# Reordering the queues of one attention tile in a two-layer gated cross-attention kernel

## The chip, the cores and the metric

The kernel runs on one core of one Trainium2 chip. The metric is the device time of one execution in microseconds, as the median of several runs; lower is better. The core has a matrix engine (TensorE, PE in the views; its weight loads are PEld), a vector engine (VectorE, DVE), a scalar engine (ScalarE, ACT), a general engine (GpSimd, POOL) and SyncE (SP), which here issues every DMA. Each engine works through its own instruction queue in program order; between engines only semaphores order the work, so an instruction that waits also holds back everything behind it in its queue.

## The reference

Four batches of 1024 rows of width 1024 pass two gated layers, each with a cross-attention part and a feed-forward part:

```
x = x + tanh(g_xattn[0]) * fp8_blockwise_product(layernorm(x), ctx)
x = x + tanh(g_ffn[0])   * ternary_product(int8_quantised(rmsnorm(layernorm(x))), W0)
x = x + tanh(g_xattn[1]) * attention(layernorm(x), ctx, ctx)      # 8 heads of 128 rows, softmax over 1024
x = x + tanh(g_ffn[1])   * moe(layernorm(x), router_w, Wa, Wb)    # 8 experts of rank 128, top 2
```

The int8 scale of the second step is one maximum over the whole tensor, so the first step must end for all rows before the second can begin. The attention of the third step takes a head as 128 rows of the sequence: `qk` has 1024 x 1024 entries for each head, contracted over 128 rows. The arithmetic is kept near float32 by splitting operands into a high and a low float16 part and adding three products (high·high, high·low, low·high).

## The kernel before

The 4096 rows are 32 tiles of 128. A first phase computes step one for all tiles. After one point where all engines meet (`go`), a second phase computes the other three steps, and this is the phase that the change touches. One tile of it is one head of the attention.

In the second phase the tiles are software-pipelined. In its loop step n every engine works on tile n, and also on pieces of tiles n-2 to n+2 that are set between the pieces of tile n by hand. The order of the calls in each engine's loop is the order of its queue. Names that the text uses, all with tile n:

- `scores(n, c)`, c = 0 to 7 (line 1064, its matmuls line 1080): PE, 128 rows of `qk` into one of two PSUM buffers `sc`. It waits until `exp(n, c-2)` has emptied that buffer.
- `row_maxima(n, c)` (VectorE, line 1585), then `exp(n, c)` (ScalarE, lines 864 and 872), then `row_factor(n, c)` (GpSimd, lines 708 and 710, the reciprocal of the row's sum), then `prob_high(n, c)` (ScalarE, line 885), then `prob_low(n, c)` (VectorE, line 1590), then `turn_probs(n, c)` (a DMA transpose, line 503). Chunk c of the softmax goes through these six in this order, each on another engine than the one before.
- `values(n, h)`, h = 0, 1 (PE, lines 1101 to 1103) takes four turned chunks each; `finish_x3(n, h)` (VectorE, line 1600) adds its result and `stats_x3` takes the row statistics (ending in line 1608). Both halves use one PSUM bank. `values(n-1, 1)` stands in step n.
- For the experts of tile n-1: `ln_factors` (GpSimd, 675 to 679), `rows_full`, `rows_high` (ScalarE, 909, 914), `rows_low` (VectorE, 1612), `turn_rows` (DMA, 510), `row_norm` (GpSimd, 697 to 704), `router` and `hidden(n-1, h)` (PE), `route` (VectorE, 1624 to 1639, twelve tiny instructions), `router_exp` (ScalarE), `weigh_hidden` (VectorE, 1647), `hidden_high` (ScalarE, 924), `hidden_low` (GpSimd, 694), `turn_hidden` (DMA, 516).
- For tile n-2: `output` (PE), `finish_x4` (VectorE, 1660), `store_out` (DMA).
- For tile n+1: `ternary` (PE, 1118), `finish_x2` (VectorE, 1558 and after), `query_full`, `query_high` (ScalarE, 890, 895), `query_low` (GpSimd, 683), `key_high` (ScalarE, 808), `key_low` (VectorE, 1580). For tile n+2: `quantise_full` (VectorE, 1437 and 1443) and `quantise_round` (VectorE, 1552), `load_k`, `load_x1`, `turn_quantised` (DMA).

PE's order in a step is: scores 0, ternary, scores 1, first half of output 0, values(n-1, 1), scores 2, second half of output 0, scores 3, output 1, scores 4, scores 5, router, hidden 0, scores 6, half of hidden 1, scores 7, the other half, values(n, 0). These are 208 matmuls of 512 columns and 16 small ones.

## Time and profile before

| | |
|---|---|
| median of 3 runs (lowest, highest) | 1982.26 us (1982.2, 1985.46) |
| the profiled execution: its own time, its span | 1985.46 us, 1983.7 us |
| PE busy | 1851.1 us, 93% |
| DVE, ACT, POOL busy | 1559.9, 1264.0, 846.4 us |
| mean granted TensorE clock | 0.986 |
| DMA share over the span, in 16 engines | 0.81 |

The span is the time from the first to the last instruction of the profiled execution. The second phase begins some 470 us into it and fills the rest. In that phase PE is busy for 97 to 100 us of every 100 until 1900 us.

### The profile page before, as it was taken

To read this page: it belongs to the slowest core of one execution; us is meant where nothing else is said; L and a number is where in the kernel's file an instruction comes from. 1 tells how busy PE (TensorE), PEld (TensorE's weight loads), DVE (VectorE), ACT (ScalarE), POOL (GpSimd) and SP (SyncE) were. 2 spreads that over 40 slices of the span, in tenths; PEclk is the share of its full clock that TensorE was granted. 3 is DMA by queue.
4 is the path that set the end of the run, shared out by engine and by line. 5 is a ranking of instruction groups with operands and counts; after the bars stand their busy time and mean duration, and the time that the engine had idled before them with its cause. 6 is when DMAs were issued, how large, how long until landed. Compare 5 with 4: busy or idle time off the path is not lost.

```text
span 1983.7 us, 26460 instructions
## 1 busy us (share of the span) xinstructions
PE 1851.1 (93%) x8968; PEld 838.5 (42%) x8968; DVE 1559.9 (79%) x2386; ACT 1264.0 (64%) x2045; POOL 846.4 (43%) x1100
## 2 busy tenths in 40 slices
PE   1699999996699999999999999999999999999998
PEld 0244444442244444444444444444444444444443
DVE  8899999888877777777777777777777777777662
ACT  4798999675656665666665665656656665666650
POOL 3555565333344443444444443443444444444420
PEclk9999999998799999999999999999999999999998
DMA  9587777797888888878888888888888888888772
GB/s 210 160 207 201 225 199 189 190 210 221 159 151 170 169 178 170 168 154 166 170 163 174 165 171 169 170 174 169 160 162 169 164 170 167 165 172 168 152 143 54
DMA packets 923975, 340.50 MB, mean 172 GB/s; under 512 B 849728, under 2 KB 898880, under 8 KB 923840
## 3 DMA queue, kind: packets, MB, share of 16 engines
q1 hardware_dynamic: 923840, 338.81, 80.9%
q8 instruction: 71, 1.16, 0.2%
q14 instruction: 64, 0.52, 0.1%
HBM read 93.36 MB, written 33.55 MB: 64 GB/s over the span
## 4 chain that ended last, share of the span: by engine, by line
PE 73%; issue 4%; DVE 2%; POOL 2%; DMA 1%; ACT 1%; SPq 0%; POOLq 0%; DVEq 0%
PE sc L1080 16%; PE accs L1060 11%; PE accs L1062 11%; PE accs L1061 11%; PE accs L1101 6%; PE accs L1118 6%; PE accs L1102 6%; PE accs L1103 6%; POOL slot L599 1%; DMA slot<-slot 1%; POOL slot L592 1%; PE accs L1129 0%; DMA wb_lo<-in_L_ffn_Wa 0%; DVE tiny L1585 0%; PE accs L1131 0%
## 5 line engine op out<-in xcount | busy, mean ns | idle before, releaser
L1590 DVE SCALAR_TENSOR_TENSOR slot<-arena,tiny,slot 128x1024 f16<-128x1024 f32 x256 | 346.4, 1353 | 169.1 <-ACT slot L885 165.6
L885 ACT ACTIVATE slot<-arena,tiny 128x1024 f16<-128x1024 f32 x256 | 290.9, 1145 | 251.8 <-POOL tiny L710 247.0
L1080 PE MATMUL sc<-arena,slot 128*128 128x512 f16 x1536 | 375.8, 383 | 19.7 <-ACT arena L872 17.3
L708 POOL TENSOR_SCALAR tiny<-tiny 128x1 f32<-128x1 f32 x256 | 117.4, 459 | 519.1 <-ACT arena L872 519.1
L1585 DVE TENSOR_REDUCE tiny<-sc 128x1 f32<-128x1024 f32 x256 | 311.7, 1218 | 20.0 <-PE sc L1080 20.0
L872 ACT ACTIVATE arena<-sc,tiny,head_tab 128x1024 f32<-128x1024 f32 x256 | 308.4, 1205 | 8.6
L1080 PEld LDWEIGHTS sc<-arena,slot 128*128 128x128 f16 x1536 | 147.9, 98 | 211.8 <-ACT arena L872 32.2
L710 POOL TENSOR_TENSOR tiny<-tiny,neg_one 128x1 f32<-128x1 f32 x256 | 224.7, 878 | 21.3
L1101 PE MATMUL accs<-probs,arena 128*128 128x512 f16 x512 | 196.1, 383 | 12.3 <-issue 10.8
L864 ACT ACTIVATE tiny<-tiny,head_tab 128x1 f32<-128x1 f32 x256 | 74.3, 290 | 207.3 <-DVE tiny L1585 207.3
L1060 PE MATMUL accs<-wb_hi,slot 128*128 128x512 f16 x512 | 194.1, 379 | 2.7 <-DMA slot<-slot 2.7
L1102 PE MATMUL accs<-probs,arena 128*128 128x512 f16 x512 | 195.9, 383 | 0.0
L1103 PE MATMUL accs<-probs,arena 128*128 128x512 f16 x512 | 195.8, 382 | 0.0
L1061 PE MATMUL accs<-wa_both,slot 128*128 128x512 f16 x512 | 195.5, 382 | 0.0
L1060 PE MATMUL accs<-wa_both,slot 128*128 128x512 f16 x512 | 195.5, 382 | 0.0
L1062 PE MATMUL accs<-wa_both,slot 128*128 128x512 f16 x512 | 195.5, 382 | 0.0
L1061 PE MATMUL accs<-wb_lo,slot 128*128 128x512 f16 x512 | 194.0, 379 | 0.0
L1062 PE MATMUL accs<-wb_hi,slot 128*128 128x512 f16 x512 | 194.0, 379 | 0.0
L1019 PE MATMUL sc<-probs,slot 128*128 128x512 f16 x768 | 171.2, 382 | 7.9 <-DVE arena L1357 7.9
L1019 PE MATMUL sc<-wa_both,slot 128*128 128x512 f16 x768 | 171.9, 380 | 0.0
L694 POOL TENSOR_TENSOR slot<-slot 128x512 f16<-128x512 f32 x62 | 71.9, 1159 | 217.5 <-ACT slot L924 217.5
L1118 PE MATMUL accs<-tern,slot 128*128 128x512 f16 x512 | 117.3, 383 | 5.8 <-DMA slot<-slot 5.8
(214 smaller groups left out, 2907.3 us busy)
## 6 DMA issues: line engine op xcount, KB each, us to landing
arena<-in_x SPq DMA_DIRECT2D x32, 512.0 KB, 4.0
x_scratch<-arena SPq DMA_DIRECT2D x32, 512.0 KB, 3.7
slot<-x_scratch SPq DMA_DIRECT2D x32, 512.0 KB, 3.3
slot<-in_ctx SPq DMA_DIRECT2D x32, 512.0 KB, 4.2
out<-arena SPq DMA_DIRECT2D x31, 512.0 KB, 3.6
slot<-in_L_ffn_Wa SPq DMA_DIRECT2D x12, 512.0 KB, 4.5
slot<-in_L_ffn_Wb SPq DMA_DIRECT2D x9, 512.0 KB, 5.2
wb_hi<-in_ctx SPq DMA_DIRECT2D x64, 64.0 KB, 2.3
```

Of the source, the lines that this page charges most:

```text
L872: act.activation(chunk_buffers(n, c)[0], sc[:, c % 2, :], ACT.Exp, bias=nbias[c % 2][:], scale=head_tab[:, n, 1:2], accum_out=rsum[c % 4][ ...
L885: act.activation(high, full, ACT.Identity, scale=rinv[c % 4][:]).then_inc(s_ph.sem, 1)
L1019: mm = pe.matmul(sc[:, j % 2, h * HALF:(h + 1) * HALF], lhs[:, cols], rhs[:, k, h * HALF:(h + 1) * HALF], start=start, stop=stop)
L1060: pe.matmul(accs[:, a, :], lhs_hi, r_hi[:, k, cols], start=k == 0, stop=False)
L1061: pe.matmul(accs[:, a, :], lhs_hi, r_lo[:, k, cols], start=False, stop=False)
L1062: mm = pe.matmul(accs[:, a, :], lhs_lo, r_hi[:, k, cols], start=False, stop=k == KB - 1)
L1080: mm = pe.matmul(sc[:, c % 2, h * HALF:(h + 1) * HALF], q[i][:, c * P:(c + 1) * P], k[j][:, h * HALF:(h + 1) * HALF], start=start, stop=stop)
L1101: pe.matmul(accs[:, ACC_V, :], v[0][:, cols], PT[:, h, j, :], start=j == 0, stop=False)
L1102: pe.matmul(accs[:, ACC_V, :], v[0][:, cols], PT[:, h, KB + j, :], start=False, stop=False)
L1103: mm = pe.matmul(accs[:, ACC_V, :], v[1][:, cols], PT[:, h, j, :], start=False, stop=j == KB - 1)
L1585: dve.tensor_reduce(nmx[c % 2][:], sc[:, c % 2, :], AX.X, ALU.max, negate=True).then_inc(s_mx.sem, 1)
L1590: dve.scalar_tensor_tensor(out=low, in0=full, scalar=rinv[c % 4][:], in1=high, op0=ALU.mult, op1=ALU.subtract).then_inc(s_pl.sem, 1)
```

## The change

Only the order of calls in the second phase's loops changes, on all five queues. No instruction is added, removed or given another size, and every semaphore wait keeps its meaning. In the queue of SP `turn_keys(n)` moves from behind `turn_probs(n, 3)` to the front, `load_k` and `load_x1` change places around `turn_probs(n, 1)`, and `store_out` moves up. On PE the first half of `hidden(n-1, 1)` goes ahead of `scores(n, 6)` and the second half ahead of `scores(n, 7)`. On DVE, ACT and POOL the pieces for the other tiles get other places between the chunks.

```diff
@@ SP
                 if cur:
+                    turn_keys(n)
                     turn_probs(n, 0)
-                if quant:
+                if is_x(n + 2) and n >= -1:
+                    load_k(n + 2)
+                if cur:
+                    turn_probs(n, 1)
+                if is_x(n + 2) and n >= 1:
                     load_x1(n + 2)
-                if cur:
-                    turn_probs(n, 1)
                 if prev:
                     turn_rows(n - 1)
-                if quant:
-                    load_k(n + 2)
                 if cur:
                     turn_probs(n, 2)
                     turn_probs(n, 3)
-                    turn_keys(n)
+                if before and n - 2 < TILES - 1:
+                    store_out(n - 2)
                 if quant:
                     turn_quantised(n + 2)
...
@@ POOL
                 if cur:
                     row_factor(n, 0)
+                if nxt:
+                    ln_factors(n + 1, l3_st, l3_p, mv3, a3_, rs3, nb3)
+                if cur:
                     row_factor(n, 1)
                 if nxt:
-                    ln_factors(n + 1, l3_st, l3_p, mv3, a3_, rs3, nb3)
+                    query_low(n + 1)
                 if prev:
                     ln_factors(n - 1, l4_st, l4_p, mv4, a4, rs4, nb4)
                 if cur:
                     row_factor(n, 2)
-                if nxt:
-                    query_low(n + 1)
-                if cur:
-                    row_factor(n, 3)
                 if prev:
                     row_norm(n - 1)
                 if cur:
+                    row_factor(n, 3)
                     row_factor(n, 4)
-                    row_factor(n, 5)
                 if prev and cur:
                     hidden_low(n - 1, 0)
                 if cur:
+                    row_factor(n, 5)
                     row_factor(n, 6)
...
@@ ACT
                     exp(n, 1)
+                if nxt:
+                    query_full(n + 1)
+                if cur:
                     prob_high(n, 1)
                 if nxt:
-                    query_full(n + 1)
                     query_high(n + 1)
+                if cur:
+                    exp(n, 2)
                 if prev:
                     rows_full(n - 1)
                     rows_high(n - 1)
                 if cur:
-                    exp(n, 2)
                     prob_high(n, 2)
                     exp(n, 3)
                     prob_high(n, 3)
                     exp(n, 4)
-                    exp(n, 5)
                 if prev:
                     router_exp(n - 1)
                 if cur:
                     prob_high(n, 4)
+                if prev:
+                    hidden_high(n - 1, 0)
+                if cur:
+                    exp(n, 5)
                     prob_high(n, 5)
                     exp(n, 6)
                 if prev:
-                    hidden_high(n - 1, 0)
-                if cur:
+                    hidden_high(n - 1, 1)
+                if cur:
+                    prob_high(n, 6)
                     exp(n, 7)
-                if prev:
-                    hidden_high(n - 1, 1)
-                if cur:
-                    prob_high(n, 6)
                     prob_high(n, 7)
...
@@ PE
                     hidden(n - 1, 0, every)
+                    hidden(n - 1, 1, early)
                 if cur:
                     scores(n, 6)
                 if prev:
-                    hidden(n - 1, 1, early)
+                    hidden(n - 1, 1, late)
                 if cur:
                     scores(n, 7)
-                if prev:
-                    hidden(n - 1, 1, late)
-                if cur:
                     values(n, 0, every)
...
@@ DVE
-                if cur:
-                    row_maxima(n, 1)
                 if nxt:
                     finish_x2(n + 1)
                 if cur:
+                    row_maxima(n, 1)
                     prob_low(n, 0)
                 if nxt:
                     key_low(n + 1)
+                if cur:
+                    prob_low(n, 1)
                 if prev:
                     finish_x3(n - 1, 1)
                     stats_x3(n - 1, 1)
...
                 if quant:
                     quantise_full(n + 2)
                 if cur:
-                    row_maxima(n, 4)
                     prob_low(n, 3)
-                    row_maxima(n, 5)
                 if quant:
                     quantise_round(n + 2)
+                if cur:
+                    row_maxima(n, 4)
...
                 if cur:
+                    row_maxima(n, 5)
                     row_maxima(n, 6)
                     prob_low(n, 5)
-                    row_maxima(n, 7)
                 if prev:
                     weigh_hidden(n - 1, 1)
...
                 if cur:
+                    row_maxima(n, 7)
                     prob_low(n, 6)
```

The queue of VectorE in the middle of a step, before, from `prob_low(n, 2)` on. The names are tiles: slot12 and slot13 hold the probabilities of even and odd chunks, slot5 is the working row of `quantise_full`, slot7 its rounded result, `sc` the scores in PSUM.

```order
L1590 SCALAR_TENSOR_TENSOR slot12<-arena3,tiny,slot12 128x1024
L1437 SCALAR_TENSOR_TENSOR slot5<-slot0,row_tab,gamma_b 128x1024
L1443 TENSOR_SCALAR slot5<-slot5,row_tab 128x1024
L1585 TENSOR_REDUCE tiny<-sc 128x1
L1590 SCALAR_TENSOR_TENSOR slot13<-arena3,tiny,slot13 128x1024
L1585 TENSOR_REDUCE tiny<-sc 128x1
L1552 TENSOR_SCALAR slot7<-slot5 128x1024
L1660 SCALAR_TENSOR_TENSOR arena3<-accs,tiny,arena3 128x512
```

The same place in the changed kernel, where all lines of this engine have a number that is higher by one:

```order
L1591 SCALAR_TENSOR_TENSOR slot12<-arena3,tiny,slot12 128x1024
L1438 SCALAR_TENSOR_TENSOR slot5<-slot0,row_tab,gamma_b 128x1024
L1444 TENSOR_SCALAR slot5<-slot5,row_tab 128x1024
L1591 SCALAR_TENSOR_TENSOR slot13<-arena3,tiny,slot13 128x1024
L1553 TENSOR_SCALAR slot7<-slot5 128x1024
L1586 TENSOR_REDUCE tiny<-sc 128x1
L1661 SCALAR_TENSOR_TENSOR arena3<-accs,tiny,arena3 128x512
```

The maximum of chunk 4 has moved behind `prob_low(n, 3)` and `quantise_round`, and the maximum of chunk 5 has left this stretch: it now stands behind `route`, `prob_low(n, 4)` and the first `weigh_hidden`.

The queue of ScalarE at the end of a step, before, from `exp(n, 4)` on (864 with 872 is one `exp`, 885 is `prob_high`, 918 `router_exp`, 924 `hidden_high`):

```order
L872 ACTIVATE arena3,tiny<-sc,tiny,head_tab 128x1024
L864 ACTIVATE tiny<-tiny,head_tab 128x1
L872 ACTIVATE arena3,tiny<-sc,tiny,head_tab 128x1024
L918 ACTIVATE tiny<-tiny 128x8
L885 ACTIVATE slot12<-arena3,tiny 128x1024
L885 ACTIVATE slot13<-arena3,tiny 128x1024
L864 ACTIVATE tiny<-tiny,head_tab 128x1
L872 ACTIVATE arena3,tiny<-sc,tiny,head_tab 128x1024
L924 CAST slot10<-slot6 128x512
L864 ACTIVATE tiny<-tiny,head_tab 128x1
L872 ACTIVATE arena3,tiny<-sc,tiny,head_tab 128x1024
L924 CAST slot10<-slot6 128x512
```

The same place in the changed kernel:

```order
L872 ACTIVATE arena3,tiny<-sc,tiny,head_tab 128x1024
L918 ACTIVATE tiny<-tiny 128x8
L885 ACTIVATE slot12<-arena3,tiny 128x1024
L924 CAST slot10<-slot6 128x512
L864 ACTIVATE tiny<-tiny,head_tab 128x1
L872 ACTIVATE arena3,tiny<-sc,tiny,head_tab 128x1024
L885 ACTIVATE slot13<-arena3,tiny 128x1024
L864 ACTIVATE tiny<-tiny,head_tab 128x1
L872 ACTIVATE arena3,tiny<-sc,tiny,head_tab 128x1024
L924 CAST slot10<-slot6 128x512
L885 ACTIVATE slot12<-arena3,tiny 128x1024
L864 ACTIVATE tiny<-tiny,head_tab 128x1
```

Before, an `exp` stood ahead of the `prob_high` of the chunk before it; now `exp` and `prob_high` alternate chunk by chunk.

## Rows read from the trace of the kernel before

**Rows 1.** Chain that ended last: start us, us, engine, tile, line, count (scores 4, 5)
```profile
586.01 2.67 PE sc L1080 x12
631.38 2.67 PE sc L1080 x12
...
1909.47 2.67 PE sc L1080 x12
```

**Rows 2.** Timeline of PE, first matmul of values(n-1, 1): start us, us, [idle before]
```profile
1208.46 0.38 PE L1101 MATMUL accs<-probs,arena 128*128 128x512 f16 x1 [0.23 <-issue]
```

**Rows 3.** Timeline of DVE, one step and the start of the next
```profile
1201.56 1.28 DVE L1590 SCALAR_TENSOR_TENSOR slot<-arena,tiny,slot 128x1024 f16<-128x1024 f32 x1 [1.96 <-ACT slot L885]
...
1203.42 1.21 DVE L1585 TENSOR_REDUCE tiny<-sc 128x1 f32<-128x1024 f32 x1
...
1205.68 1.23 DVE L1585 TENSOR_REDUCE tiny<-sc 128x1 f32<-128x1024 f32 x1 [0.45 <-PE sc L1080]
1206.82 1.28 DVE L1558 SCALAR_TENSOR_TENSOR slot<-accs,tiny,slot 128x1024 f32<-128x1024 f32 x1
...
1209.58 1.23 DVE L1590 SCALAR_TENSOR_TENSOR slot<-arena,tiny,slot 128x1024 f16<-128x1024 f32 x1
1210.73 1.28 DVE L1580 SCALAR_TENSOR_TENSOR arena<-slot,head_tab,arena 128x1024 f16<-128x1024 f32 x1
...
1225.72 1.27 DVE L1437 SCALAR_TENSOR_TENSOR slot<-slot,row_tab,gamma_b 128x1024 f32<-128x1024 f32 x1
1227.03 0.75 DVE L1443 TENSOR_SCALAR slot<-slot,row_tab 128x1024 f32<-128x1024 f32 x1
...
1231.37 0.68 DVE L1552 TENSOR_SCALAR slot<-slot 128x1024 f16<-128x1024 f32 x1
...
1235.49 1.28 DVE L1590 SCALAR_TENSOR_TENSOR slot<-arena,tiny,slot 128x1024 f16<-128x1024 f32 x1
1236.69 0.69 DVE L1647 TENSOR_TENSOR slot<-accs,tiny 128x512 f32<-128x512 f32 x1
...
1247.33 1.28 DVE L1590 SCALAR_TENSOR_TENSOR slot<-arena,tiny,slot 128x1024 f16<-128x1024 f32 x1 [1.96 <-ACT slot L885]
```

**Rows 4.** Timeline of ACT, same step
```profile
1204.67 0.29 ACT L864 ACTIVATE tiny<-tiny,head_tab 128x1 f32<-128x1 f32 x1 [3.15 <-DVE tiny L1585]
...
1206.19 1.14 ACT L808 ACTIVATE arena<-slot,head_tab 128x1024 f16<-128x1024 f32 x1
1207.29 1.15 ACT L885 ACTIVATE slot<-arena,tiny 128x1024 f16<-128x1024 f32 x1
...
1217.81 1.24 ACT L909 ACTIVATE slot<-arena,tiny 128x1024 f32<-128x1024 f32 x1 [1.66 <-POOL tiny L679]
1219.08 1.04 ACT L914 CAST slot<-slot 128x1024 f16<-128x1024 f32 x1
1220.03 0.29 ACT L864 ACTIVATE tiny<-tiny,head_tab 128x1 f32<-128x1 f32 x1
...
1246.15 1.15 ACT L885 ACTIVATE slot<-arena,tiny 128x1024 f16<-128x1024 f32 x1 [2.10 <-POOL tiny L710]
```

**Rows 5.** Timeline of POOL, same step
```profile
1206.68 0.57 POOL L710 TENSOR_TENSOR tiny<-tiny,neg_one 128x1 f32<-128x1 f32 x1
...
1210.97 1.46 POOL L710 TENSOR_TENSOR tiny<-tiny,neg_one 128x1 f32<-128x1 f32 x1
...
1225.97 1.85 POOL L710 TENSOR_TENSOR tiny<-tiny,neg_one 128x1 f32<-128x1 f32 x1
```

**Rows 6.** Chain that ended last, in step 1 of the phase
```profile
527.78 0.76 DVE arena L1600
...
529.30 0.22 DVE tiny L1608
...
531.75 1.25 ACT slot L909
...
533.97 0.30 ACT tiny L864
```

More of the change, by code:

```diff
@@ L537, in _ @@
                 if cur:
+                    turn_keys(n)
                     turn_probs(n, 0)
-                if quant:
-                    load_x1(n + 2)
+                if is_x(n + 2) and n >= -1:
+                    load_k(n + 2)
                 if cur:
                     turn_probs(n, 1)
+                if is_x(n + 2) and n >= 1:
+                    load_x1(n + 2)
                 if prev:
                     turn_rows(n - 1)
-                if quant:
-                    load_k(n + 2)
                 if cur:
@@ L555, in _ @@
                     turn_probs(n, 5)
-                if before and n - 2 < TILES - 1:
-                    store_out(n - 2)
                 if prev and cur:
@@ L967, in _ @@
                     prob_high(n, 4)
-                    prob_high(n, 5)
-                    exp(n, 6)
                 if prev:
@@ L972, in _ @@
                 if cur:
-                    exp(n, 7)
+                    exp(n, 5)
+                    prob_high(n, 5)
+                    exp(n, 6)
                 if prev:
@@ L977, in _ @@
                     prob_high(n, 6)
+                    exp(n, 7)
                     prob_high(n, 7)
@@ L1709, in _ @@
                 if cur:
-                    prob_low(n, 1)
                     row_maxima(n, 2)
+                if before:
+                    finish_x4(n - 2, 0)
+                if cur:
+                    row_maxima(n, 3)
+                if n == 1:
+                    output_low(4)
                 if prev:
                     rows_low(n - 1)
-                if cur:
-                    row_maxima(n, 3)
-                if before:
-                    finish_x4(n - 2, 0)
-                if n == 1:
-                    output_low(4)
                 if cur:
```

## The prediction

> **What bounds the kernel now.** I read the page's busy table first: PE is busy for 93% of the span, far ahead of the others, so the first question is whether it has any idle time left to win in the phase that changes. The chain that ended last answers it. The pair scores 4, scores 5 comes once a step, and it is on that chain in every step: from 586.01 to 1909.47 us there are 29 steps, 45.64 us each in the mean, and the shortest take 45.37 us (586.01 to 631.38) [rows 1]. In such a step the rows on the chain are matmuls back to back, so 45.37 us is what 208 matmuls and the router cost. Only (45.64 - 45.37) x 29 = 8 us can be won in the whole steady stretch. What takes it away is a wait of PE at one place: the first matmul of values(n-1, 1), which needs chunk 7 of the softmax turned [rows 2].
>
> That place matters, because it shows that a second loop is almost as long as PE's: the loop over the softmax chunks on VectorE, ScalarE and GpSimd. To see it, take the timelines of these three over one step and follow chunk 7. prob_low(n-1, 7) starts at 1201.56 and its successor at 1247.33, 45.77 us later [rows 3]; values(n-1, 1) begins at 1208.46, 6.9 us after that start, a little late [rows 2]. So before, two loops of nearly equal length run beside each other. PE's matmuls are the same after the change and PE can't get quicker than 45.37. The question is the length of the other loop.
>
> **The change part by part.** PE: scores 6 and 7 come 12 matmuls later in the step. At the pitch of the page's step (45.37 us over 208 large matmuls, 0.22 us each) that is 2.6 us. Nothing is added, so PE's own floor stays. But values(n-1, 1) keeps its place, so the time from scores 7 to it, in which chunk 7 must go through six stations, shrinks by 2.6 us. In exchange hidden 1 ends 1.3 us sooner. Cost by itself: none, as long as the softmax loop keeps up.
>
> The softmax loop, worked out anew from the rows. I set prob_low(n-1, 7) to start at 0. The prices, all start to start:
> - VectorE from prob_low 7 up to the start of prob_low 0: 8.02 us with a wait of 0.45 inside, so 7.57 of work; a maximum is 1.14 (1205.68 to 1206.82); prob_low is 1.15 to 1.20 before its successor starts [rows 3].
> - maximum to exp: 1.25 (1203.42 to 1204.67) [rows 3, 4].
> - exp to prob_high of the same chunk when nothing is in the way: 2.62 (1204.67 to 1207.29, with the reciprocal at 1206.68 for 0.57) [rows 4, 5].
> - exp to the next ScalarE instruction 1.52; prob_high or key_high to the next 1.10; rows_full to rows_high 1.27; rows_high to the next 0.95 [rows 4].
> - prob_high to prob_low: 1.18 (1246.15 to 1247.33) [rows 3, 4].
> - finish_x3 through its statistics: 1.52 and 0.22 (527.78, 529.30), some 1.7 [rows 6].
> - quantise_full 2.0 (1225.72 to 1227.78), quantise_round 0.6, weigh_hidden 0.65; quantise_round through finish_x4 and route to prob_low 4: 4.12 (1231.37 to 1235.49) [rows 3].
>
> The new order then gives: finish_x2 goes ahead of maximum 1, the work up to prob_low 0 is the same, so maximum 1 starts at 6.43, exp 1 at 7.68. prob_high 1 could start at 10.4 (behind query_full). prob_low 1 now stands ahead of finish_x3(n-1, 1), so it is on the way: with prob_high 1 at 10.8 (why, below) prob_low 1 is at 12.0, finish_x3 13.2, maximum 2 14.9, exp 2 16.15. values(n-1, 1) has ended by then (6.9 + 24 x 0.22 + 0.2 = 12.4), so PE isn't waited for. rows_full and rows_high now stand between exp 2 and prob_high 2: 17.67, 18.94, prob_high 2 at 19.9, exp 3 at 21.0. prob_low 2 is at 21.1, quantise_full from 22.3 to 24.3. prob_high 3 could start at 23.6; with 24.4 (below) prob_low 3 is at 25.6, quantise_round 26.8, maximum 4 27.4, exp 4 28.65, prob_high 4 31.3, prob_low 4 32.45 (route, at 26.8 + 4.12 + 1.14 = 32.05, is just hidden beside it). Then weigh_hidden 33.65, and only now maximum 5 at 34.3 and exp 5 at 35.55. From here the chunks go strictly one behind the other on ScalarE, 2.62 + 1.10 = 3.72 each, because exp 6 stands behind prob_high 5 and exp 7 behind prob_high 6: exp 6 39.3, exp 7 43.0, prob_high 7 45.6, prob_low 7 of the next step at 46.8. Before, exp 5 stood ahead of prob_high 4 and exp 7 ahead of prob_high 6, and these waits lay beside each other.
>
> **The two blocked reciprocals.** GpSimd's reciprocal (line 710) takes 0.57 us at 1206.68, and 1.46 us at 1210.97 and 1.85 us at 1225.97 [rows 5]. At 1210.97 VectorE runs key_low (1210.73 for 1.28), at 1225.97 it runs quantise_full (1225.72 for 1.27, then 1227.03 for 0.75) [rows 3]; the slow ones end when these end, or up to 0.4 us later. In the new order row_factor 1 is due at 9.4, inside key_low (8.7 to 10.0), so prob_high 1 moves from 10.4 to 10.8; row_factor 3 is due at 22.7, inside quantise_full (22.3 to 24.3), so prob_high 3 moves from 23.6 to 24.4. Together 1.15 us of the 46.8. From the trace alone the bounds are: no block in the new phase, 45.65, and both with the 0.4 us on top, 47.6. I take 46.7, nearer to the blocked rows, as both reciprocals of this step that fell into key_low and quantise_full came out long, and the new order puts one into each again.
>
> The Trainium skill ("SBUF — State Buffer", section "Who interferes with whom") states that a VectorE instruction with two SBUF inputs contends with a GpSimd instruction that reads SBUF, and that the later one waits for the whole of the other, while tensor_reduce never contends. The rows agree: the long ones lie under scalar_tensor_tensor with both inputs in SBUF, and 1206.68 beside a PSUM-fed one has its 0.57 [rows 3, 5]. By that rule both reciprocals are blocked and the loop is 46.8; without it, 45.65 and the change costs nothing.
>
> **SP and DMA.** turn_keys goes behind turn_probs(n-1, 7), not ahead of it, so chunk 7 isn't later by it; it delays turn_probs(n, 0), which is due only at 8.8 and needed by values(n, 0) much later. load_k now waits for key_low (9.9) in front of turn_probs 1, due at 13.2. store_out waits for finish_x4, at about 29.3, ahead of turn_quantised, wanted a step later, and of turn_probs 4, due at 33.7. Each is 0, bounds 0 to 0.3 a step (no row shows these queues in the new order; a late landing would be one of chunk 5 before prob_high 7). turn_rows: rows_low starts at 20.0 in place of 18.6 (before, 1219.08 + 1.1 = 1220.2 against 1201.56); PE comes to the router 18.6 us after the start of values(n-1, 1), so at 25.5, 5.5 after rows_low: just enough, 0 to 0.5 of delay, and what it costs PE there it doesn't wait for at values.
>
> **Sum.** A step goes to 46.7 from 45.64, +1.06. There are 30 such steps from values(1, 1) to values(31, 1): +32. Less about 1 because the loop starts with some slack in the first of them. In step 1 of the phase, which is bound by the chain finish_x3, rows_full, exp 2, exp 2 no longer waits behind rows_full and rows_high: it would start at 527.78 + 1.7 + 1.25 = 530.7 in place of 533.97, of which exp 3 keeps some 2 us [rows 6] (the other side: 0 if PE gets it from elsewhere). The tail has the same instructions and the same waits; 0. Total +32 - 1 - 2 = +29. The profiled execution took 1985.46 us (1983.7 of span), so it would be 2014; that execution is the slowest of the three shown, and from the median of 1982.26 it is 2011. I say 2010.
>
> **The rivals.** (1) The softmax loop fits under PE: the blocks fall elsewhere or handoffs overlap more than I think, and its length is 45.37 or less. Then the wait at values vanishes, -8, and step 1 gives -2: 1972. For it: my sum without blocks is 45.65, only 0.3 off, and PE has fewer turns from one chunk's work to the next; against it: the strict alternation at the end, 3.72 us for each of three chunks, is no matter of phase. (2) The loop is 45.5 to 45.8, as before: one block in place of two, and the wait at values is what it was: 1978 to 1986. (3) A second wait joins: the DMA of the turned rows, or exp 5 (done 1.71 after 35.55, at 37.3) is late for scores 7, which PE reaches 30.7 us after values(n-1, 1), at 37.6. With 0.3 us of spare that turns into a wait of PE as soon as exp 5 is 0.3 us later; at a loop of 47.6 it is 30 x 1.96 - 3 = +56: 2038. The side on which the change ends is decided at one point: whether prob_low 7 returns after more or less than 45.6 us.
>
> **How the numbers follow.** Forecast (loop 46.2 to 47.2, +14 to +44, 1996 to 2026) 0.58; rival 1 0.17; rival 2 0.16; rival 3 0.09. A measurement here tells about 0.2% (4 us) from nothing. Faster takes rival 1 and a sliver of 2: 0.18; same is the rest of rival 2: 0.14; slower 0.68. The range for 8 in 10 reaches down into rival 1 and up over most of the forecast's own: 1975 to 2026; the forecast's own is 1996 to 2026.
>
> **What would show it.** Right: the pair scores 4, 5 returns every 46.2 to 47.2 us; PE idles about 1 us a step, at values(n-1, 1) and hardly elsewhere; ScalarE's largest wait is for the reciprocal in chunks 5 to 7; VectorE no longer waits for PE at finish_x3(n-1, 1); two reciprocals a step are long. Wrong: steps of 45.4 us with PE idle nowhere; or the wait of PE sits at scores 7 or the router; or prob_high 3 starts within 2.7 us of exp 3.

## The result and the profile after

The reordered kernel is slower: 2031.21 us in the median of four runs (2029.14 to 2034.0), against 1982.23 us of the kernel before on the same chip (1981.37 to 1985.46). The ratio is 1.0244, 95% interval 1.0227 to 1.0262. The forecast was 2010 us with a range of 1975 to 2026. The direction was right, and the size was too small: +28 us forecast, +49 us measured. The time lies outside the range.

The page of the kernel after: span and instructions, the busy table, the engines' shares of the chain that ended last, and two groups on the softmax path (count, then busy us and mean ns of one, then idle before it).

```profile
span 2031.0 us, 26460 instructions
PE 1856.8 (91%) x8968; PEld 838.4 (41%) x8968; DVE 1542.6 (76%) x2386; ACT 1265.5 (62%) x2045; POOL 773.8 (38%) x1100
DVE 21%; ACT 20%; issue 20%; POOL 10%; PE 7%; DMA 5%; SPq 0%; ACTq 0%; DVEq 0%; POOLq 0%
L864 ACT ACTIVATE tiny<-tiny,head_tab 128x1 f32<-128x1 f32 x256 | 73.9, 289 | 338.1 <-DVE tiny L1586 338.0
L710 POOL TENSOR_TENSOR tiny<-tiny,neg_one 128x1 f32<-128x1 f32 x256 | 160.9, 628 | 21.3
```

The instructions are those of before and PE's busy time is 5.7 us longer, so 42 of the 47 us of span are idle time of PE. The chain says whose loop holds it: PE has 7% of it, VectorE, ScalarE and GpSimd together half, where the chain of before ran matmul after matmul through every step [rows 1]. ScalarE's largest wait is now for the maxima (L864, 338 us).

**Where the 47 us are.** I take `finish_x3(n, 1)` as the mark of a tile (line 1600 before, 1601 after) and read its starts from VectorE's timeline.

| stretch | before | after | difference |
|---|---|---|---|
| first mark (tile 0) | 527.78 | 532.00 | +4.2 |
| the step from tile 0 to 1 | 47.91 | 48.51 | +0.6 |
| 28 steps from tile 1 to 29, mean | 45.62 | 47.22 | 28 x 1.60 = +44.7 |
| undisturbed one of these | 45.37 to 45.38 | 46.83 to 46.86 | +1.47 |
| the last two steps | 91.46 | 90.56 | -0.9 |
| from the last mark to the end | 39.1 | 37.8 | -1.3 |

The sum is +47.3, the difference of the two spans. An undisturbed step is the 46.8 us that the prediction had summed. The rest of the growth is in two lines that it had wrong: the mean step stands 0.37 us above the undisturbed one (0.25 before), and the start of the phase loses 4.8 us instead of gaining 2.

**The loop of the softmax, as predicted.** VectorE in one step after (start, us, operation, idle before it). L1591 is prob_low, L1586 a maximum, L1438 and L1444 quantise_full.

```profile
1227.50 1.28 DVE L1591 SCALAR_TENSOR_TENSOR slot<-arena,tiny,slot 128x1024 f16<-128x1024 f32 x1 [4.03 <-ACT slot L885]
1233.85 1.17 DVE L1586 TENSOR_REDUCE tiny<-sc 128x1 f32<-128x1024 f32 x1
...
1249.61 1.28 DVE L1438 SCALAR_TENSOR_TENSOR slot<-slot,row_tab,gamma_b 128x1024 f32<-128x1024 f32 x1
1250.93 0.76 DVE L1444 TENSOR_SCALAR slot<-slot,row_tab 128x1024 f32<-128x1024 f32 x1
1253.32 1.28 DVE L1591 SCALAR_TENSOR_TENSOR slot<-arena,tiny,slot 128x1024 f16<-128x1024 f32 x1 [1.64 <-ACT slot L885]
...
1260.17 1.28 DVE L1591 SCALAR_TENSOR_TENSOR slot<-arena,tiny,slot 128x1024 f16<-128x1024 f32 x1 [0.30 <-ACT slot L885]
1261.37 0.68 DVE L1648 TENSOR_TENSOR slot<-accs,tiny 128x512 f32<-128x512 f32 x1
1261.97 2.35 DVE L1586 TENSOR_REDUCE tiny<-sc 128x1 f32<-128x1024 f32 x2
...
1274.35 1.28 DVE L1591 SCALAR_TENSOR_TENSOR slot<-arena,tiny,slot 128x1024 f16<-128x1024 f32 x1 [2.37 <-ACT slot L885]
```

Counted from prob_low 7 at 1227.50, maximum 1 starts at 6.35 (forecast 6.43), prob_low 3 at 25.8 (25.6), prob_low 4 at 32.7 (32.45), and prob_low 7 comes back at 46.85 (46.8). ScalarE's end of the same step shows the stretch that decides, exp 5 (1263.22) to prob_high 7 (1273.17):

```profile
1256.38 0.29 ACT L864 ACTIVATE tiny<-tiny,head_tab 128x1 f32<-128x1 f32 x1 [3.09 <-DVE tiny L1586]
...
1262.09 0.62 ACT L924 CAST slot<-slot 128x512 f16<-128x512 f32 x1 [1.95 <-DVE slot L1648]
1263.22 0.29 ACT L864 ACTIVATE tiny<-tiny,head_tab 128x1 f32<-128x1 f32 x1 [0.52 <-DVE tiny L1586]
...
1266.89 0.28 ACT L864 ACTIVATE tiny<-tiny,head_tab 128x1 f32<-128x1 f32 x1
...
1270.57 0.28 ACT L864 ACTIVATE tiny<-tiny,head_tab 128x1 f32<-128x1 f32 x1
...
1273.17 1.15 ACT L885 ACTIVATE slot<-arena,tiny 128x1024 f16<-128x1024 f32 x1 [1.00 <-POOL tiny L710]
```

Exp 5, 6 and 7 follow each other at 3.67 us. Exp 4 (1256.38) to prob_low 7 is 17.97 us.

**Where PE waits.** The waits of PE over 700 to 1880 us (total, times, longest), and the wait of the step above:

```profile
PE accs L1132 <- DMA slot<-slot: 26.4, 22, 3.0
PE accs L1104 <- issue: 11.1, 11, 1.6
...
1253.01 0.18 PE L1132 MATMUL accs<-rw_hl,slot 128*128 128x16 f16 x1 [1.24 <-DMA slot<-slot]
```

The larger part is at the router (L1132), for the turned rows, and values(n-1, 1) (L1104) has 11 waits in 25 steps. Of the kernel before the same window has 4.6 us in all, at values.

### The profile page after: what moved, and what is told of

It reads as the page before. It is cut to its first block, busy times and chain, and to the rows that moved or that the text cites. A ratio compares the mean times of both kernels' runs of the same rounds, so it can differ in the third digit from the quotient of the medians.

```text
span 2031.0 us, 26460 instructions
## 1 busy us (share of the span) xinstructions
PE 1856.8 (91%) x8968; PEld 838.4 (41%) x8968; DVE 1542.6 (76%) x2386; ACT 1265.5 (62%) x2045; POOL 773.8 (38%) x1100
## 3 DMA queue, kind: packets, MB, share of 16 engines
q8 instruction: 71, 1.16, 0.2%
## 4 chain that ended last, share of the span: by engine, by line
DVE 21%; ACT 20%; issue 20%; POOL 10%; PE 7%; DMA 5%; SPq 0%; ACTq 0%; DVEq 0%; POOLq 0%
ACT slot L885 9%; DVE tiny L1586 7%; ACT arena L872 6%; POOL tiny L710 5%; DVE tiny L1220 4%; POOL tiny L708 4%; DVE slot L1591 3%; DMA probs<-slot 3%; ACT tiny L864 3%; DVE arena L1601 2%; ACT slot L909 2%; DVE slot L1559 2%; DMA slot<-slot 2%; DVE slot L1648 1%; DVE slot L1553 1%
## 5 line engine op out<-in xcount | busy, mean ns | idle before, releaser
L1591 DVE SCALAR_TENSOR_TENSOR slot<-arena,tiny,slot 128x1024 f16<-128x1024 f32 x256 | 328.2, 1282 | 306.0 <-ACT slot L885 305.9
L1083 PE MATMUL sc<-arena,slot 128*128 128x512 f16 x1536 | 371.2, 382 | 19.2 <-ACT arena L872 17.0
L708 POOL TENSOR_SCALAR tiny<-tiny 128x1 f32<-128x1 f32 x256 | 100.1, 391 | 689.8 <-ACT arena L872 689.8
L1586 DVE TENSOR_REDUCE tiny<-sc 128x1 f32<-128x1024 f32 x256 | 306.5, 1207 | 16.5 <-PE sc L1083 15.1
L864 ACT ACTIVATE tiny<-tiny,head_tab 128x1 f32<-128x1 f32 x256 | 73.9, 289 | 338.1 <-DVE tiny L1586 338.0
L1083 PEld LDWEIGHTS sc<-arena,slot 128*128 128x128 f16 x1536 | 150.1, 98 | 204.8 <-ACT arena L872 19.5
L1104 PE MATMUL accs<-probs,arena 128*128 128x512 f16 x512 | 196.9, 385 | 23.3 <-issue 21.1
L710 POOL TENSOR_TENSOR tiny<-tiny,neg_one 128x1 f32<-128x1 f32 x256 | 160.9, 628 | 21.3
L1121 PE MATMUL accs<-tern,slot 128*128 128x512 f16 x512 | 117.9, 385 | 5.8 <-DMA slot<-slot 5.8
L694 POOL TENSOR_TENSOR slot<-slot 128x512 f16<-128x512 f32 x62 | 71.7, 1156 | 125.2 <-ACT slot L924 125.2
```

The lines of the kernel that those rows point to most:

```text
L710: pool.tensor_tensor(rinv[c % 4][:], rsum[c % 4][:], neg_one[:], ALU.pow).then_inc(s_ri.sem, 1)
L1083: mm = pe.matmul(sc[:, c % 2, h * HALF:(h + 1) * HALF], q[i][:, c * P:(c + 1) * P], k[j][:, h * HALF:(h + 1) * HALF], start=start, stop=stop)
L1104: pe.matmul(accs[:, ACC_V, :], v[0][:, cols], PT[:, h, j, :], start=j == 0, stop=False)
L1586: dve.tensor_reduce(nmx[c % 2][:], sc[:, c % 2, :], AX.X, ALU.max, negate=True).then_inc(s_mx.sem, 1)
L1591: dve.scalar_tensor_tensor(out=low, in0=full, scalar=rinv[c % 4][:], in1=high, op0=ALU.mult, op1=ALU.subtract).then_inc(s_pl.sem, 1)
```

## The experiments

The reordering has four parts that can be put back one by one: PE, SP, and on VectorE, ScalarE and GpSimd a first half of the step (up to prob_low and prob_high 3 or so) and a second half (chunks 4 to 7). "Step" below is an undisturbed one, read as above. Each ratio is against the kernel before on the same chip.

### Which part costs what

**pe_old_in_new.** The kernel after with PE's queue of before.

```diff
 # PE, kernel after
                     hidden(n - 1, 0, every)
-                    hidden(n - 1, 1, early)
                 if cur:
                     scores(n, 6)
                 if prev:
-                    hidden(n - 1, 1, late)
+                    hidden(n - 1, 1, early)
                 if cur:
                     scores(n, 7)
+                if prev:
+                    hidden(n - 1, 1, late)
```

> The changed kernel with the queue of PE alone put back (scores 6 ahead of the first half of hidden 1, scores 7 ahead of the second). Theory A (the loss is the loop through VectorE, ScalarE and GpSimd, 46.85 us a step without a wait on PE in it): the undisturbed step stays 46.85 us and the time 2022 to 2034 us. Rival B (the 2.6 us later scores 6 and 7 are the cause): the step returns to 45.4 and the time to 1980 to 1990 us.

Measured: 2060.25 us, ratio 1.0391 [1.0373, 1.0409], step 47.91. Neither of the two expectations held. It is slower than the kernel after by 1.06 us a step, so PE's new order does not cause the loss but hides part of it. PE's waits in 700 to 1880 us name a place where the kernel after has none, the scores, for an exp:

```profile
PE sc L1083 <- ACT arena L872: 51.8, 25, 2.3
```

That is the wait that rival 3 of the prediction named, scores 7 waiting for the late exp 5, 2.07 us in each of 25 steps. With the new order PE comes to scores 7 later.

**pe_new_in_old.** The reverse: the kernel before with only PE's queue new.

> The kernel before with the new queue of PE alone. Theory A: scores 7 ends 2.6 us later, of which 2.0 us were slack ahead of the last maximum, so the undisturbed step grows from 45.38 to at most 46.0 us and the time is 1982 to 2002 us. Rival B: the step is near 46.85 and the time 2020 us or more.

Measured: 2005.4 us, 1.0116 [1.0096, 1.0136], step 45.8. PE waits 14.9 us in 26 times at values(n-1, 1), 4.6 us in 12 times in the kernel before. Handing chunks 6 and 7 over later costs 0.4 us in the undisturbed step. The prediction had put 0 on it "as long as the softmax loop keeps up"; the loop of before had no 0.4 us to give.

**sp_new_in_old** and **head_new_only.** The kernel before with SP's new queue alone, and with SP's and the first half of the other three engines.

> The kernel before with the new order of SP's queue alone. The prediction put its cost at 0 to 0.3 us a step: 1981 to 1992 us. Rival (turn_keys between chunk 7 and chunk 0 delays what PE waits for): an undisturbed step over 45.8 us, more than 1996 us.

> The kernel before with the new first half of the step on ScalarE, GpSimd and VectorE and the new SP; PE and everything from chunk 4 on stay as before. In tail_old_head_new the loop through the turned rows, the router, hidden and scores 7 took 46.83 us; with the old PE scores 7 comes 2.6 us sooner in it: 45.4 to 46.2 us a step, 1983 to 2008 us. Rival (the new first half costs it by itself, whatever PE does): 46.8, 2025 us or more.

Measured: 1985.71 us (1.0011 [0.9997, 1.0024], step 45.37) and 1986.27 us (1.001 [0.9999, 1.0021], step 45.53). Neither costs anything that can be told from nothing. In head_new_only prob_high 3 is as late as in the kernel after (3.95 us behind exp 3), and the step still comes to only 0.16 us over the one before.

**tail_old_head_new.** The kernel after with the second half of before on VectorE, ScalarE and GpSimd.

> The changed kernel with the order from chunk 4 on put back on ScalarE, GpSimd and VectorE (exp 5 ahead of prob_high 4, exp 7 ahead of prob_high 6, maxima 4, 5 and 7 early); the first half of the step, PE and SP stay new. Theory A, as the prediction's sum has it (the strict alternation at the end costs the time): the loop falls under PE's length or near it, an undisturbed step of 45.4 to 45.8 us, 1980 to 1994 us. Rival C (the first half costs it: maximum 1 behind finish_x2, prob_low 1 ahead of finish_x3): the step stays at 46.5 or more, 2015 us or more.

Measured: 2029.16 us, 1.0231 [1.0214, 1.0249], step 46.83. The theory expected the gain, and it did not come: the old second half is no cure under PE's new order. With PE's old order the same kernel is head_new_only, so here the new one costs 1.30 us a step. Its chain shows a loop of other parts (start, us, what):

```profile
1336.97 1.24 DVE slot L1613
1338.26 4.42 DMA slot<-slot
1343.28 0.23 PE accs L1063
...
1354.95 1.31 PE sc L1083 x6
1356.29 1.24 DVE tiny L1586
1357.55 0.30 ACT tiny L864
...
1359.75 1.16 POOL slot L694
1360.91 1.23 POOL tiny L708
1362.22 0.59 POOL tiny L710
1362.83 1.16 ACT slot L885
```

It goes from the turned rows through the router and all hidden matmuls to scores 7, and then GpSimd does `hidden_low` (L694, 1.16) ahead of the sum of chunk 7, and the 1.23 that L708 takes there follows. This loop is as long as that of the kernel after (46.83 and 46.85), but its second half runs through other parts; I take the equal length for chance.

**tail_new_head_old** and **head_old_rest_new.** The kernel before with the new second half alone, and with the new second half and PE's new order.

> The kernel before with the new order from chunk 4 on, on ScalarE, GpSimd and VectorE; the first half of the step, PE and SP stay as before. Theory A by the prediction's sum: exp 3 comes 22.1 us after prob_low 7 with the old first half, and 26.0 us follow to the next prob_low 7 in the changed kernel: a step of 47.5 to 48.3 us, 2040 to 2070 us. Theory H (the first half alone makes it): 45.4 to 46.2 us, under 2010 us.

> The kernel before with the new order on PE and, from chunk 4 on, on ScalarE, GpSimd and VectorE; the first half of the step and SP stay as before. If the second half of the new order is a chain of 26.0 us from exp 3 to the next prob_low 7 whatever stands ahead of it, the step is 22.1 + 26.0 = 48.1 us (47.7 to 48.4) and the time 2055 to 2075 us. If the first half of the new order alone makes the loss, 45.4 to 46.2 us and under 2005 us.

Measured: 2155.84 us (1.0863 [1.0835, 1.0892], step 51.2) and 2116.23 us (1.0668 [1.0638, 1.0699], step 49.1 to 49.4 in 12 of 28, longer in the others). Both are above what was expected, and in both PE waits at the scores for an exp (95.2 us in 46 times, and 41.3 us in 24). In the first these are two waits a step, 1.35 us at scores 6 for exp 4 and 2.79 at scores 7 for exp 5, and behind the second the granted clock is 0.57 over 1328 to 1332 us (1.2 GHz in that stretch, 2.4 around it). That returns in each of 26 steps over 600 to 1900 us. From the like stretch in step 1 of the kernel after (below), where eight matmuls take 0.43 us in place of 0.215, I estimate some 1.7 of the 51.2 us for it. So the new second half is what costs, and the new first half belongs to it: with it PE doesn't wait for exp 4, also in pe_old_in_new. The costs don't add: under the new first half and PE's new order, the old second half and the new one give the same step.

### Why the second half costs

The step held four candidates: the two blocked instructions, the alternation of exp and prob_high at the end (exp 7 behind prob_high 6), maximum 5 and exp 5 behind route, prob_low 4 and weigh_hidden, and finish_x2 ahead of maximum 1.

**short_quant_new.**

```diff
 # VectorE, quantise_full and quantise_round, kernel after
-                dve.scalar_tensor_tensor(out=Y[n == 1][:], ...
+                cut = slice(0, D if n < 3 else 64)
+                dve.scalar_tensor_tensor(out=Y[n == 1][:, cut], ...
```

From tile 3 on `quantise_full` works on 64 of the 1024 columns, and `quantise_round` (not shown) uses another constant and operation. The quantised product is then another one, and only the time is of use.

> The changed kernel with quantise_full of tiles 3 and later on 64 of the 1024 columns (the rest of the row keeps older data, so the quantised product is another one); VectorE sits idle behind it anyway, waiting for prob_high 3. Theory L (the reciprocal of chunk 3 is held up by quantise_full): line 710 of chunk 3 falls from 1.06 to 0.58 us and line 708 from 1.09 to 0.23, prob_high 3 starts 1.3 us sooner, and the undisturbed step falls from 46.85 to 45.4 to 45.9 us, 1982 to 2000 us. Rival (no hold-up, the GpSimd durations are the profiler's): the step stays 46.85, 2028 us.

Measured: 1997.09 us, 1.0063 [1.0045, 1.008], step 45.5. GpSimd's two instructions for chunk 3, above in the kernel after, below here:

```profile
1249.89 1.08 POOL L708 TENSOR_SCALAR tiny<-tiny 128x1 f32<-128x1 f32 x1 [2.50 <-ACT arena L872]
1251.06 1.05 POOL L710 TENSOR_TENSOR tiny<-tiny,neg_one 128x1 f32<-128x1 f32 x1
```

```profile
1327.95 0.22 POOL L708 TENSOR_SCALAR tiny<-tiny 128x1 f32<-128x1 f32 x1 [2.50 <-ACT arena L872]
1328.25 0.57 POOL L710 TENSOR_TENSOR tiny<-tiny,neg_one 128x1 f32<-128x1 f32 x1
```

They take 2.13 us beside quantise_full and 0.79 without it. The step falls by 1.35, just these 1.34 (VectorE's own shorter work lies beside them), and the stretch behind them keeps its length: prob_high 3 to prob_low 7 is 22.21 us in the kernel after and 22.22 here. So the softmax loop is what holds the step after, and the block under quantise_full is on it with all of its length. A larger gain could not have shown, as PE has hardly a wait left here (9.7 us in 7 times). That this repairs the step doesn't say that the block is what the change brought in: under quantise_full a reciprocal was long before too [rows 5].

**max1_first_new.**

```diff
 # VectorE, kernel after
+                if cur:
+                    row_maxima(n, 1)
                 if nxt:
                     finish_x2(n + 1)
                 if cur:
-                    row_maxima(n, 1)
                     prob_low(n, 0)
```

> The changed kernel with one call put back on VectorE: the maximum of chunk 1 ahead of finish_x2. Theory H (the first half of the step makes both long loops): exp 1 starts about 1.9 us sooner, its reciprocal no longer falls into key_low, fx3 is then bound by PE's values at 12.4 us: an undisturbed step of 45.9 to 46.3 us, 1993 to 2012 us. Rival T (the second half makes it alone): 46.85 stays, 2028 us.

Measured: 2080.51 us, 1.0485 [1.0463, 1.0508], step 48.07. Missed. In the kernel after query_full (ScalarE) and ln_factors (GpSimd) stand ahead of prob_high 1, and both wait for finish_x2. With maximum 1 first they only come later: ScalarE waits 68.4 us in 24 times at query_full (L890). Three queues had been moved together, and one alone put back is worse than none.

**exp5_early_new.** The kernel after with chunk 5 early again in three queues. Exp 7 stays behind prob_high 6.

```diff
 # GpSimd: row_factor(n, 5) ahead of hidden_low(n - 1, 0)
 # ScalarE
                     exp(n, 4)
+                    exp(n, 5)
                 if prev:
                     router_exp(n - 1)
...
-                    exp(n, 5)
                     prob_high(n, 5)
 # VectorE
                     row_maxima(n, 4)
+                    row_maxima(n, 5)
                 if before:
                     finish_x4(n - 2, 1)
...
-                    row_maxima(n, 5)
                     row_maxima(n, 6)
```

> The changed kernel with chunk 5 alone put back early: maximum 5 ahead of finish_x4 and route on VectorE, exp 5 ahead of router_exp and prob_high 4 on ScalarE, its row_factor ahead of hidden_low on GpSimd. Theory A (the late exp 5 makes the last stretch of the softmax loop): prob_high 5 is ready when hidden_high 0 ends, exp 6 starts some 2.5 us sooner: an undisturbed step of 45.4 to 46.3 us, 1984 to 2012 us. Rival (the router loop of tail_old_head_new takes over, as it did there): 46.8 us, 2025 us or more.

Measured: 1986.44 us, 1.0003 [0.9989, 1.0017], step 45.52. The whole loss is gone, and PE waits 4.6 us in 4 times. ScalarE, to be set beside the rows of the kernel after:

```profile
1236.52 0.29 ACT L865 ACTIVATE tiny<-tiny,head_tab 128x1 f32<-128x1 f32 x1 [3.09 <-DVE tiny L1587]
...
1238.04 0.28 ACT L865 ACTIVATE tiny<-tiny,head_tab 128x1 f32<-128x1 f32 x1
...
1243.48 1.15 ACT L886 ACTIVATE slot<-arena,tiny 128x1024 f16<-128x1024 f32 x1
1244.53 0.28 ACT L865 ACTIVATE tiny<-tiny,head_tab 128x1 f32<-128x1 f32 x1
...
1248.19 0.28 ACT L865 ACTIVATE tiny<-tiny,head_tab 128x1 f32<-128x1 f32 x1
```

Exp 5 comes 1.52 us behind exp 4, in place of 6.84, and is done while route and prob_low 4 run. Exp 6 (1244.53) and exp 7 (1248.19) still follow at 3.66 us, so the alternation is still there, with one chunk less in it. Exp 4 to prob_low 7 is 15.47 us in place of 17.97.

**exp7_early_pe_old** and **exp5_early_pe_old.** Both on PE's old order, against pe_old_in_new with its step of 47.91. The first puts maximum 7 and exp 7 early again, the second chunk 5.

> As pe_old_in_new, with exp 7 put back ahead of prob_high 6 on ScalarE and maximum 7 ahead of weigh_hidden 1 on VectorE. If the late exp 5 costs it: no change, 47.9 us a step, 2055 to 2065 us. If the strict alternation at the end costs it: 46.5 us or less, under 2025 us.

> As pe_old_in_new (47.91 us a step, its loop going from exp 5 through scores 7 on PE), with chunk 5 put back early. If the late exp 5 is what costs it: 45.5 to 46.3 us, 1984 to 2012 us. If the alternation of exp 7 and prob_high 6 costs it: 47.9 us, 2055 us or more.

Measured: 2061.49 us (1.0385 [1.0353, 1.0417], step 47.91) and 1987.33 us (1.0013 [0.9997, 1.0029], step 45.52). Exp 5 early repairs everything, under the old PE order as under the new. Exp 7 early changes nothing, but this run can't price the alternation. Its chain that ended last, from the end of exp 5 to exp 1 of the next tile (start, us, what; L1083 scores, L1121 ternary, L1561 finish_x2, L1588 a maximum):

```profile
1329.34 0.20 ACT arena L872
...
1329.58 1.47 PE sc L1083 x6
...
1338.82 1.29 PE sc L1083 x6
1340.12 3.47 PE accs L1121 x16
...
1343.68 1.30 DVE slot L1561
...
1346.53 1.10 DVE tiny L1588
...
1347.65 0.30 ACT tiny L864
```

Exp 5 releases scores 7, and PE goes on through hidden, values and scores 0 to ternary, for which finish_x2 and maximum 1 wait. Under PE's old order, the loop that sets the step passes exp 5 but neither exp 6 nor exp 7. In the kernel after it passes all three, and exp 7 alone was not moved back there.

### What disturbs single steps

Of the 28 steps after, 18 are 46.83 to 46.86 us and 10 are longer, up to 49.10. Step 15 (48.50) is the one of the rows above: prob_low 7 at 1227.50 has waited 4.03 us, behind a prob_high 7 that waited for a DMA. ScalarE, then the DMA queues over 1218 to 1230 us, then how long the transposes of L503 took from issue to landing in 1210 to 1235 us:

```profile
1226.32 1.15 ACT L885 ACTIVATE slot<-arena,tiny 128x1024 f16<-128x1024 f32 x1 [2.65 <-DMA probs<-slot]
...
q8 instruction: 1, 0.02, 0.5%
...
DMA to landing us min/median/max: 4.2/4.4/6.4
```

The packet of the queue "instruction" is one of 16 KB at 1224.2 us. From the trace's packet records I read that from there on 17 packets of 256 bytes take 1.4 to 1.6 us instead of 0.02. Of the 444 packets of this size that take over 0.8 us after 600 us, 414 lie within 3 us of one of these 16 KB packets, which come about every 26 us (before: 637 of 740). Two causes were open: that the fetch of PE's instructions disturbs the transposes, or that something in the work of these tiles does.

**fetch_shift_new.** The kernel after with 64 tiny matmuls more on PE before the second phase. They move the places where a fetch falls, and no work of a tile.

```diff
+            for _ in range(64):
+                pe.matmul(accs[:, ACC_TERN, 0:16], wa_hi[:, 0, 0:P], wa_hi[:, 0, 0:16], start=True, stop=True)
             ternary(0)
```

> The changed kernel with 64 tiny matmuls of 16 columns put in front of the second phase, on PE, which waits there anyway: 128 instructions, half of what one 16 KB packet of the instruction queue brings. Theory F (a step is lengthened when such a packet falls into a transpose that is waited for): the undisturbed step stays 46.85, but other steps are the long ones: steps 10, 15 and 19, long by 1.0 to 1.7 us in the changed kernel, are normal, and others take their place. Rival (the disturbance belongs to the tiles or the data): the same steps are long. Time 2028 to 2038 us.

Measured: 2035.84 us (1.0258 [1.0231, 1.0286]). The long steps after were 5, 6, 7, 10, 15, 19, 20, 24, 28 and 29. Of these 5, 6, 10, 15, 20, 24 and 29 are now ordinary (46.86 to 46.88), and 7, 19 and 28 are 0.2 to 0.3 us long; 3, 8, 12, 13, 17, 22, 26 and 27 are long instead (47.40 to 48.87 us). The mean is the same (47.22 and 47.23). So most of the disturbance goes with the instructions' position, not with the tile.

### Two attempts at a better kernel

**rf7_first_old** and **values_first_old.** On the kernel before. The first lets GpSimd do the sum and reciprocal of chunk 7 ahead of `hidden_low(n - 1, 1)`:

```diff
                     row_factor(n, 6)
-                if prev and cur:
-                    hidden_low(n - 1, 1)
                 if cur:
                     row_factor(n, 7)
+                if prev and cur:
+                    hidden_low(n - 1, 1)
```

The second does the same, sets turn_hidden behind turn_probs(n-1, 7), and values(n-1, 1) ahead of the first half of output(n-2, 0).

> The kernel before with one call moved on GpSimd: row_factor(n, 7) ahead of hidden_low(n-1, 1). Theory A (before the change the softmax loop is only just as long as PE's, and its last link is row_factor 7 behind hidden_low, 3.2 us from exp 7 to its end in place of 0.9): prob_high 7 starts about 2 us sooner, the wait of PE at values(n-1, 1) goes, every undisturbed step is 45.37 us and most disturbed ones too: 1972 to 1979 us. Rival (the wait at values comes from the DMA alone): no change within 3 us.

> The kernel before with three moves: values(n-1, 1) ahead of the first half of output(n-2, 0) on PE, turn_hidden behind turn_probs(n, 7) on SP, row_factor(n, 7) ahead of hidden_low(n-1, 1) on GpSimd. Theory A (before the change PE loses time only where chunk 7 arrives late, by the queue of three transposes hidden, 6, 7 and by the length of the softmax loop): fx3 moves 2.6 us nearer, the transposes of 6 and 7 no longer stand behind that of hidden, and every step is 45.37 us, also those with an instruction packet: 1971 to 1978 us. Rival (something else then waits, as the rows for the router): 1980 us or more.

Measured: 1994.33 us (1.0044 [1.0027, 1.0061], step 45.7) and 1984.21 us (1.0001 [0.9992, 1.001], mean step 45.52 against 45.62). In the first, exp 7 to prob_low 7 falls from 6.46 to 4.9 us, but the transpose of hidden is later and lies ahead of those of chunks 6 and 7, and PE waits longer at values (11.8 us in 23 times). In the second this wait is down to 2.0 us in 3 times, and its gain of 28 x 0.10 = 3 us was lost in the first and last steps. Twelve of its 28 steps are 45.29 to 45.35 us, a little under the 45.37 that the prediction took for PE's least. No kernel that was run beats the one before.

## Why the prediction was wrong, point by point

- **The loop of an undisturbed step, 46.8 us: right.** Measured 46.85, with every station within 0.3 us. That GpSimd would be held up at chunks 1 and 3 was right too: under quantise_full its two instructions take 1.08 and 1.05 us, and with quantise_full cut, 0.22 and 0.57. Under key_low it was the multiplication ahead of the reciprocal, 0.74 for 0.22. By the rule of the Trainium skill ("SBUF — State Buffer", section "Who interferes with whom") that the prediction weighed, the loop was 46.8, and the trace agrees.
- **A step goes from 45.64 to 46.7, +1.06: this term failed.** It set the undisturbed length of the new loop against the mean of the old steps, disturbances included [rows 1]. Floor against floor is 45.37 to 46.85, +1.47. The disturbances stay, and in this loop they weigh more (0.37 us a step above the floor, 0.25 before), so the mean grew by 1.60. Of the 0.52 us between 47.22 and the forecast mean of 46.7, 0.37 are this disturbance, which the sum left out of the new step, and 0.15 are the loop itself. Over the 28 steps that is +44.7 in place of the +31 that the sum had for 30, 13.7 of the 18 us by which the profiled execution missed its own forecast of +29; the start gives 6.8 more, and the end takes 2.2 off. The rows were there: the prediction had 45.37 and 45.64 and named their difference as what could be won.
- **Step 1 of the phase, -2: wrong, +4.8.** The part about exp 2 held by itself: it starts 2.84 us behind finish_x3 in place of 6.19 [rows 6]. But finish_x3 came 4.2 us later. PE began values(0, 1) at 524.93 in place of 522.40, and of its 24 matmuls eight ran at the clock's lower level: the granted clock is 0.58 in the mean over 526 to 530 us (1.2 GHz in that stretch, 2.4 around it), after a wait of PE of 2.77 us (1.85 before, clock 1.00). Eight matmuls of 0.43 in place of 0.215 are 1.7 us. And the step that followed was no shorter (48.51 after, 47.91 before), so nothing of the earlier exp 2 came out of it. In the other kernels this mark lies between 527.8 and 537.5 us, in those with the old first half mostly earlier (527.8 to 533.1) than with the new one (532.0 to 537.5). I have not settled which moved call makes it late.
- **The alternation at the end as the price: shown for exp 5 alone.** The prediction gave one reason for the long end, that exp 5 no longer stands ahead of prob_high 4 nor exp 7 ahead of prob_high 6. With chunk 5 alone moved back the step is PE's again, 45.52, although exp 6 and exp 7 still follow at 3.66 us. So the late maximum 5 and exp 5 are needed for the loss: they now start behind route, prob_low 4 and weigh_hidden, where they used to lie beside them. What the late exp 7 costs in the kernel after stays open, as it was moved back only under PE's old order, where the loop doesn't pass it. The times of the sum are right.
- **PE's new order costs nothing by itself: wrong.** Alone it costs +0.4 us a step (the whole time grows by 1.16%), and with the new first half and the old second half 1.30 (46.83 against 45.53). Only with the new second half does it help: there it hides 1.06 us, because PE meets the late exp 5 at scores 7 later. The prediction saw this meeting as rival 3 and gave it 0.3 us of spare in the new order, in which no wait shows; with PE's old order the wait there is 2.07.
- **SP, 0: right** (step 45.37, ratio 1.0011 with an interval that holds 1).
- **PE idles about 1 us a step, at values(n-1, 1) and hardly elsewhere: half wrong.** It is 37.5 us in 25 steps, 1.5 each, and 26.4 of it at the router for the turned rows. In an undisturbed step PE starts values(n-1, 1) without a wait 6.06 us behind prob_low 7 and idles at the router. rows_low was forecast at 20.0 and came at 19.8; it was PE that came there 1.2 us sooner than forecast.
- **The other signs:** VectorE no longer waits for PE at finish_x3(n-1, 1) (44.4 us in 26 times before, not among the waits after, both over 700 to 1880 us): right. ScalarE's largest wait for the reciprocal: wrong, it is 128 us for the reciprocal and 266 for the maxima in 700 to 1880 us. Prob_high 3 starts 3.94 us after exp 3, not within 2.7: right.
- **The tail, 0:** -2.2 us over the last two steps and the end.

One reading of the page would have misled. GpSimd's busy time fell, and the mean reciprocal went from 878 to 628 ns: the change removes most of the contention. It is slower all the same, since the blocks that are left are on the loop that sets the step, and exp 5 is late.

## What to carry to other kernels

In a software-pipelined kernel the step is the longest of several loops, each closed through other queues. Sum the new loop's undisturbed length and compare it with the old undisturbed length, then add the old disturbance on top, or more of it when the new loop crosses more engines and DMAs. When calls move in several queues at once, ask of every short item on the critical chunk's way (here maximum 5 and exp 5) what it now stands behind and what it used to be hidden under; putting back one queue, or one call, of several can be worse than putting back none (1.0391 and 1.0485 against 1.0244).

## What was unexpected of the hardware

The fetch of an engine's instructions is a DMA transfer like the others in this trace: its queue "instruction" with the larger packets has 71 of them, 1.16 MB, one of 16 KB about every 26 us. I take it for PE's: the trace has 17936 matmuls and weight loads, some 250 for a packet, and with 128 more there are 72. It uses 0.2% of the DMA time, but of the transposes around one such packet the slowest landed 6.4 us after its issue, where the median was 4.4, with packets of 256 bytes at 1.4 us instead of 0.02. In a loop in which a DMA is waited for, single steps came out up to 1.65 us longer (46.85 to 48.50; the longest, 49.10, also held a stretch of lower clock, 0.57 over 1444 to 1448 us), and moving the instruction stream by 128 instructions moved most of the long steps.
